# A fused cross-attention and transformer block, one batch element per core: the order of work, the normalisation's turns and the bias rows redone

## The diff under test

Much of the program is reordered, and PSUM banks are placed anew. In parts:

- Layer 0: the value products of all five groups are one visit after the turn of the reciprocals; group 4 fills four row groups, with `wo0_tail` repeated four times. The eight products of zeros between the turns go; three of the six context-key blocks of part 0 stand there. Group 2's maximum is subtracted on VectorE, followed by one exponential and a sum on VectorE.
- Normalisation: `EPS` is folded into the aggregate as a second, constant half of the statistics; rows are scaled on VectorE and then turned by a transpose, the tail and the main singly, in place of a product with a scaled diagonal.
- Bias rows are broadcast to 128 partitions by a DMA and added on VectorE (the first on GpSimd), in place of a product with ones.
- Self-attention: query, key and value tails in one visit; values in three blocks (512, 512, 256), a bank each, in place of four; group 4 is divided on VectorE; value products of pair 0 stand ahead of turn 4; context keys stand between earlier turns.
- Second attention: two groups are subtracted on VectorE; scores of pair 0 stand ahead of the last query block; context values are split in halves; output 0 in two parts.
- Feed-forward: each of the five value blocks has a bank of its own; 8 products of zeros in place of 10.
- Loads: all tails and both parts of `wk2` go ahead of the three main weights of self-attention.

```diff
-WARM_UP, WARM_TURNS, WARM_AFTER_A2 = 6, 4, 10
-SUBTRACTED = ((0, 1), (0, 3))
+WARM_UP, WARM_AFTER_A2 = 6, 8
+SUBTRACTED = ((0, 1), (0, 2), (0, 3), (2, 1), (2, 3))
+BY_VECTOR = ((1, 4),)
...
-            heads0((0, 1, 2))
             turn_reciprocals()
-            heads0((3, 4)).then_inc(*fills("AV", 0, 0))
+            heads0()
...
             def turn_normalised(k):
-                products(bank("LTT", k)[:, 0:TOK], [(z[:, k, MAIN:], scaling[:, :])]).then_inc(*fills("LTT", k))
-                products(bank("LT", k)[:, 0:TOK], [(z[:, k, 0:MAIN], scaling[:, :])]).then_inc(*fills("LT", k))
+                pe.wait_ge(z_done, 2 * k + 2)
+                nc.tensor.transpose(bank("LT", k)[:, 0:TOK], z[:, k, 0:MAIN], ident).then_inc(*fills("LT", k))
...
+            def divide(a, g):
+                nc.vector.tensor_tensor(p, p, recip[:, a, g, :].unsqueeze(2).broadcast_to([128, 4, keys]), ALU.mult).then_inc(divided[a], 1)
...
             def normalise(k):
-                nc.vector.bn_stats(stats[:, k, :], x).then_inc(stats_done, 1)
+                nc.vector.bn_stats(stats[:, k, 0:6], x).then_inc(stats_done, 1)
...
-                nc.vector.tensor_scalar(ve[:, k, :], mv[:, k, 1:2], EPS, None, ALU.add).then_inc(stats_done, 1)
-                nc.vector.tensor_scalar(z[:, k, 0:MAIN], x[:, 0:MAIN], mv[:, k, 0:1], None, ALU.subtract)
+                nc.vector.tensor_scalar(centred[:, k, MAIN:], x[:, MAIN:], mv[:, k, 0:1], None, ALU.subtract)
+                nc.vector.tensor_scalar(centred[:, k, 0:MAIN], x[:, 0:MAIN], mv[:, k, 0:1], None, ALU.subtract).then_inc(centred_done, 1)
+                nc.vector.tensor_tensor(xb[:, k + 1, :], x, bias[:, k + 1, :], ALU.add).then_inc(*drains("OUT", k))
                 dve.wait_ge(rstd_done, k + 1)
-                nc.vector.tensor_scalar(scaling[:, :], ident, rstd[:, k, :], None, ALU.mult).then_inc(z_done, 1)
-                nc.vector.tensor_copy(xb[:, k + 1, :], x).then_inc(*drains("OUT", k))
+                nc.vector.tensor_scalar(z[:, k, MAIN:]..., centred[:, k, MAIN:]..., rstd[:, k, :], None, ALU.mult).then_inc(z_done, 1)
+                nc.vector.tensor_scalar(z[:, k, 0:MAIN], centred[:, k, 0:MAIN], rstd[:, k, :], None, ALU.mult).then_inc(z_done, 1)
...
+            for c in range(FB):
+                mains(WFF, bank(f"F{c}"), 0, 128 * c, True).then_inc(*fills(f"F{c}"))
```

More of the change, by code:

```diff
@@ L22 @@
 VN = [(0, 512), (512, 512), (1024, 256)]
-V1N = INNER // 4
 EPS = 1e-5
@@ L336, in residual @@
                 free("OUT", k)
[L337 to L345, removed]
-                dst, wo = bank("OUT", a)[:, 0:DIM], wo1 if a == 1 else wo2
-                if pair == 0:
-                    pe.wait_ge(ld_wo1 if a == 1 else ld_wo2, 16)
-                blocks = pair_blocks(pair)
-                pe.wait_ge(*is_drained("AV", a, pair))
-                done = products(dst, [(oT[:, m, :], wo[:, m, :]) for m in blocks], False, blocks[-1] == MB - 1)
-                if blocks[-1] == MB - 1:
-                    done.then_inc(*fills("OUT", a))
+                nc.tensor.matmul(bank("OUT", k)[:, 0:DIM], ident, xb[:, k, :], start=True, stop=False)
@@ L355, in context_keys, with output @@
+            def output(k, pair, blocks=None):
+                blocks, wo = pair_blocks(pair) if blocks is None else blocks, wo1 if k == 1 else wo2
+                for m in blocks:
+                    done = nc.tensor.matmul(bank("OUT", k)[:, 0:DIM], oT[:, m, :], wo[:, m, :], start=False, stop=(m == MB - 1))
+                if pair == PAIRS - 1:
+                    done.then_inc(*fills("OUT", k))
             def context_keys(blocks):
                 for m in blocks:
-                    part = m // len(K2_PARTS[0])
+                    part = int(m not in K2_PARTS[0])
@@ L364, in context_keys, with context_values @@
                         done.then_inc(*fills("K2", part))
-            def context_values(n):
+            def context_values(n, chunks=(0, 1)):
                 col, width = VN[n]
-                free("V2", n)
-                pe.wait_ge(ld_wv2, 16)
-                products(bank("V2", n)[0:CTX, 0:width], [(ctxT[:, c, 0:CTX], wv2[:, c, col:col + width]) for c in range(2)]).then_inc(*fills("V2", n))
+                for c in chunks:
+                    done = nc.tensor.matmul(bank("V2", n)[0:CTX, 0:width], ctxT[:, c, 0:CTX], wv2[:, c, col:col + width], start=(c == 0), stop=(c == 1))
+                    if c == 1:
+                        done.then_inc(*fills("V2", n))
@@ L377, in turn_normalised, with tail_product, tails_of_self @@
-                products(bank("LT", k)[:, 0:TOK], [(z[:, k, 0:MAIN], scaling[:, :])]).then_inc(*fills("LT", k))
+                nc.tensor.transpose(bank("LT", k)[:, 0:TOK], z[:, k, 0:MAIN], ident).then_inc(*fills("LT", k))
+            def tail_product(dst, n, rows, weights, start):
+                nc.tensor.matmul(dst[:, n * TOK:n * TOK + TOK], weights[rows, :], ntail[rows, :], start=start, stop=False)
+            def tails_of_self():
+                pe.wait_ge(*is_drained("LTT", 0))
+                for w in (WQ1, WK1, WV1):
+                    pe.wait_ge(ld_tail[w], 16 * TAIL_LOADS[w])
+                for n in range(4):
+                    free("P", n)
+                for m in range(4):
+                    for n in range(4):
+                        tail_product(bank("P", n), m, row_group(n), tails_1[:, 128 * m:128 * m + 128], m == 0)
+                free("P", 4)
+                for n in range(3):
+                    free("V1", n)
+                for m in range(4):
+                    tail_product(bank("P", 4), m, row_group(0), tails_1[:, 512 + 128 * m:640 + 128 * m], m == 0)
+                    if m < 3:
+                        _, width = VN[m]
+                        rows = row_group(m + 1)
+                        nc.tensor.matmul(bank("V1", m)[:, 0:width], ntail[rows, :], tails_1[rows, 512:512 + width], start=True, stop=False)
@@ L395, in qk_mains @@
-            def qk_mains(n):
-                kind, first, count, _, _ = QK_TILES[n]
-                w = WQ1 if kind == "Q" else WK1
-                pe.wait_ge(*is_drained("LT", 0))
-                pe.wait_ge(ld_w1[w], 16)
-                for m in range(count):
-                    done = mains(w, bank("P", n), m, 128 * (first + m), m == count - 1)
-                done.then_inc(*fills("P", n))
-            def ten_tails(w, layer, name, weights):
-                pe.wait_ge(*is_drained("LTT", layer))
-                pe.wait_ge(ld_tail[w], 16 * TAIL_LOADS[w])
+            def qk_mains(n):
+                at, total_blocks = 0, sum(count for _, _, count in P_RUNS[n])
+                for kind, first, count in P_RUNS[n]:
+                    for m in range(first, first + count):
+                        done = mains(WQ1 if kind == "Q" else WK1, bank("P", n), at, 128 * m, at == total_blocks - 1)
+                        at += 1
+                done.then_inc(*fills("P", n))
@@ L494, in _ @@
+            context_keys(range(6, 8))
             turn(1, 1)
+            context_keys(range(8, 10))
             turn(1, 2)
-            context_keys(range(5, 6))
             turn(1, 3)
-            context_keys(range(6, 7))
-            turn(1, 4)
-            residual(1)
-            for pair in range(PAIRS):
-                heads(1, pair)
-            for pair in range(PAIRS):
-                output(1, pair)
-            context_keys(range(7, MB))
+            residual(1)
+            pe.wait_ge(*is_drained("T", 1, 1))
@@ new lines, in _ @@
+            pe.wait_ge(*is_drained("T", 1, 0))
+            pe.wait_ge(*is_drained("V1", 0))
+            free("AV", 1, 0)
+            heads(1, 0)
+            turn(1, 4)
+            pe.wait_ge(*is_drained("T", 1, 3))
+            pe.wait_ge(*is_drained("T", 1, 2))
+            pe.wait_ge(*is_drained("V1", 1))
+            free("AV", 1, 1)
+            heads(1, 1)
+            pe.wait_ge(*is_drained("T", 1, 4))
+            pe.wait_ge(*is_drained("V1", 2))
+            free("AV", 1, 2)
+            heads(1, 2)
@@ L506, in _ @@
+            pe.wait_ge(*is_drained("AV", 1, 0))
+            pe.wait_ge(ld_wo1, 16)
+            output(1, 0)
+            pe.wait_ge(*is_drained("AV", 1, 1))
+            output(1, 1)
+            pe.wait_ge(*is_drained("AV", 1, 2))
+            output(1, 2)
+            free("V2", 2)
+            pe.wait_ge(ld_wv2, 16)
             context_values(2)
+            free("V2", 0)
+            context_values(0, (0,))
+            turn_normalised_tail(1)
             turn_normalised(1)
-            ten_tails(WQ2, 1, "Q2", tails_q2)
@@ L510, in _ @@
-            for n in range(len(TEN_TILES)):
-                ten_mains(WQ2, 1, "Q2", n, 0)
-            for pair in range(PAIRS):
-                scores(2, pair)
-            context_values(0)
+            q2_tails()
+            pe.wait_ge(*is_drained("LT", 1))
+            pe.wait_ge(ld_w1[WQ2], 16)
+            q2_mains(0)
+            q2_mains(1)
+            q2_mains(2)
```

(73 more changed lines are left out.)

418 lines of the change are left out of this document (222 added, 196 removed).

## The program it belongs to

```python
# layer 0: 20 heads of 8
q = heads(x @ wq0); k = heads(ctx @ wk0); v = heads(ctx @ wv0)
x = merge(softmax(q k^T / sqrt(8)) v) @ wo0 + bo0 + x
# layer 1: 20 heads of 64
n = layer_norm(x, ln1_g, ln1_b)
x = x + attention(n, n,   a1_wq, a1_wk, a1_wv, a1_wo, a1_bo)   # 128 keys
n = layer_norm(x, ln2_g, ln2_b)
x = x + attention(n, ctx, a2_wq, a2_wk, a2_wv, a2_wo, a2_bo)   # 77 keys
n = layer_norm(x, ln3_g, ln3_b)
a, gate = split(n @ ff_w1 + ff_b1, 2)
x = (a * gelu(gate)) @ ff_w2 + ff_b2 + x
```

## Where the time went without the edit

| | |
|---|---|
| time, median of 3 runs | 77.81 us (77.64 to 79.1) |
| span of the profiled execution, slowest core | 76.1 us (cores: 74.9 to 76.1) |
| granted TensorE clock, every core | 1.000 |
| PE busy / PEld | 68.9 us (91%) / 59.5 us (78%) |
| DVE / ACT / POOL busy | 32.5 / 34.4 / 15.4 us |
| chain that ended last | PE 76%, ACT 12%, DVE 6% |

### Its profile

One profiled execution on the slowest core, in us unless ns is written; L12 is line 12 of the kernel. 1 busy time (PEld: TensorE's weight loads), 2 busy tenths in 40 slices (PEclk: granted clock), 3 DMA queues, 4 the chain that ended last, 5 costly groups with the idle time before them and its releaser, 6 DMA issues.

```text
span 76.1 us, 1730 instructions; the slowest of 8 cores (74.9 to 76.1 us)
## 1 busy us (share of the span) xinstructions
PE 68.9 (91%) x648; PEld 59.5 (78%) x648; DVE 32.5 (43%) x92; ACT 34.4 (45%) x141; POOL 15.4 (20%) x23
## 2 busy tenths in 40 slices
PE   4999869997989999996999998999989998999970
PEld 4998469967979998574999996998346997988960
DVE  2005797704620377989300073249557000460350
ACT  0602499520032339899037013127998638401700
POOL 7990000000200002559300020000554300020000
DMA  0899899999899999998500000000000000000001
GB/s 11 216 184 282 237 305 294 324 278 307 249 309 368 300 274 242 278 257 255 152 11 9 0 0 0 0 9 0 0 0 0 0 0 9 0 0 0 0 0 43
DMA packets 6713, 9.89 MB, mean 130 GB/s; under 512 B 721, under 2 KB 5041, under 8 KB 6706
## 3 DMA queue, kind: packets, MB, share of 16 engines
q1 hardware_dynamic: 6512, 9.60, 43.9%
q10 hardware_dynamic: 194, 0.20, 1.2%
HBM read 9.71 MB, written 0.08 MB: 129 GB/s over the span
## 4 chain that ended last, share of the span: by engine, by line
PE 76%; ACT 12%; DVE 6%; issue 2%; POOL 1%; DVEq 0%
PE bank L251 26%; PE bank L380 13%; ACT probs L562 11%; PE bank L261 9%; PE bank L298 7%; PE bank L330 6%; PE bank L286 4%; PE bank L309 3%; PE bank L412 2%; DVE nmax L669 2%; PE bank L392 2%; PE bank L541 2%; DVE ntail L755 2%; PE bank L268 1%; POOL probs L844 1%
## 5 line engine op out<-in xcount | busy, mean ns | idle before, releaser
L562 ACT ACTIVATE probs<-bank,nmax 128x77 f32<-128x77 f32 (+1 forms) x52 | 16.9, 368 | 4.5 <-DVE nmax L669 4.5
L844 POOL TENSOR_TENSOR probs<-probs,recip 128x512 f32<-128x512 f32 (+1 forms) x10 | 8.6, 869 | 22.4 <-DVE recip L688 22.4
L562 ACT ACTIVATION_READ_ACCUMULATOR probs<-bank,nmax 128x1 f32 x52 | 12.1, 233 | 0.0
L380 PE MATMUL bank<-nT,w 128*128 128x128 f32 x80 | 10.0, 280 | 0.0
L298 PE MATMUL bank<-second,probs 128*77 128x128 f32 (+1 forms) x60 | 8.6, 276 | 1.2 <-ACT probs L562 0.8
L298 PEld LDWEIGHTS bank<-second,probs 128*77 128x77 f32 (+1 forms) x60 | 6.9, 146 | 3.6 <-issue 3.2
L380 PEld LDWEIGHTS bank<-nT,w 128*128 128x128 f32 x80 | 9.2, 192 | 0.5
L669 DVE TENSOR_REDUCE nmax<-bank 128x4 f32<-128x308 f32 (+3 forms) x17 | 7.7, 495 | 3.2 <-PE bank L286 2.5
L261 PE MATMUL bank<-zeros 128*128 128x128 f32 x48 | 7.4, 315 | 1.1 <-DVE zeros L655 1.1
L261 PEld LDWEIGHTS bank<-zeros 128*128 128x128 f32 x48 | 6.9, 226 | 1.1 <-DVE zeros L655 1.1
L848 POOL TENSOR_TENSOR rstd<-ve,half 128x1 f32<-128x1 f32 x3 | 1.7, 551 | 28.7 <-DVE ve L742 28.7
(11 more groups left out here) (99 smaller groups left out, 96.9 us busy)
## 6 DMA issues: line engine op xcount, KB each, us to landing
w<-in_w SPq DMA_DIRECT2D x5, 640.0 KB, 8.3
wo<-in_wo SPq DMA_DIRECT2D x2, 800.0 KB, 12.6
wk<-in_wk SPq DMA_DIRECT2D x2, 640.0 KB, 8.8
wv<-in_wv SPq DMA_DIRECT2D x1, 1280.0 KB, 17.0
w<-in_w SPq DMA_DIRECT2D x1, 400.0 KB, 7.5
second<-in_second SPq DMA_DIRECT2D x1, 384.0 KB, 5.8
first_k<-in_first_k SPq DMA_DIRECT2D x2, 128.0 KB, 3.3
tails_qk<-in_tails SPq DMA_DIRECT2D x4, 64.0 KB, 5.9
```

What stands on the lines that cost most here:

```text
L380: return nc.tensor.matmul(dst[:, n * TOK:n * TOK + TOK], w1[:, w, col:col + 128], nT[:, :], start=False, stop=last)
L562: done = nc.scalar.activation(probs[:, g, c], bank("S", a, tile)[:, j * keys:j * keys + keys], ACT.Exp, bias=nmax[:, a, g, first + j:first ...
L844: nc.gpsimd.tensor_tensor(p, p, recip[:, a, g, :].unsqueeze(2).broadcast_to([128, 4, keys]), ALU.mult).then_inc(norm_done, 1)
```

## Measured

The edit saved 4.9% of the run time.

The changed kernel takes 74.65 us (median of 4, 73.68 to 75.97) against 77.88 us before; the ratio is 0.951, interval 0.943 to 0.959. On a second chip it was 74.45 against 77.93 us, ratio 0.947 (0.940 to 0.954). The profiled execution took 73.68 us with a span of 71.9 us on its slowest core, where the kernel before had 76.1. On the chip of the first four experiments every kernel, the one before too (80.14 us), had a lowered clock in mid-run (in the four traces 0.81 from about 30 us on, to about 36 us on core 0 and 45 us on core 4), so those four are judged by stretches of core 0 outside it.

The account below looks back on a forecast made before the run. TensorE was taken to bound most of the span, ScalarE's exponentials both layer 1 softmaxes. Terms 0.4 + 1.2 + 0.3 + 1.4 - 0.4 + 1.2 + 0.5 = 4.6 us, 77.8 to about 73.2, taken as 73.5; range 71.8 to 75.8.

Parts of the forecast that it names:

- Layer 0, 0.4 us earlier: Layer 0: context keys replace sixteen records of zeros, VectorE gets another subtraction and sum; heads end about 0.4 us earlier.
- Normalisations, 0.4 us each and 0.3 us for fewer zeros: Three normalisations: no added epsilon, one transpose record, tail first; 1.2 us saved, 0.3 more where four zero records go.
- Value tails ahead of the first scores, 0.4 us: Self-attention: value tails put before the first scores were to cost 0.4 us.
- Self-attention, 1.4 us: Self-attention after the last exponentials: the output was to be ready for its statistics 1.4 us sooner than the former 8.6.
- its first reason: Self-attention's end: the last group divided on VectorE, named first among the reasons for 1.4 us less.
- Second attention, 1.2 us: Second attention: two groups lose about 0.8 us of ScalarE each, VectorE takes over half back, scores start 0.5 us earlier.
- Feed-forward, 0.5 us: Feed-forward's end: gated blocks ready singly shrink the 1.44 us of last products and their waits by 0.5 us.
- Loads would not be waited for: Loads: another order with 0.3 MB more, but the first main weights are wanted only at about 22 us.
- The way to the other side, half a clock in one stage: TensorE, with fewer zeros and more short waits, at half clock through one stage: some 5 us back, ending near 79 us.

Follow-up runs that it names:

- the first four experiments: Changed kernel with one part undone in each: self-attention's end, second attention's exponentials, normalisation's turn, or load order; 76.98 to 78.37 us on the disturbed chip.

## Looking back

### Why the prediction held, and where its steps did not

**The main cause.** The kernel is faster, 74.65 us from 77.88, because TensorE, which is busy for 90% of the span, has less to do on the path, and because the softmaxes of layer 1 make it wait less. TensorE's busy time fell by 4.3 us and the slowest span by 4.2 us. That its records count one for one is shown by runs. With the eight products of zeros (1.78 us of records) put back between layer 0's turns, layer 0 took 1.79 us longer and the kernel 76.26 us, where it took 74.45 without them on the same chip. With one product of 0.27 us added at each of three outputs, the stretches grew by 0.26 to 0.28 us each. With ScalarE's exponentials of the second attention as before, that stretch took 1.33 us longer. With the normalised rows turned by a product again, each of three normalisations took 0.26 us longer. The value products of layer 0, made in one visit, gave about 1 us by the timelines; no run put them back. Together this is more than the gain, since other parts of the change cost time: three blocks of context keys moved into layer 0 (1.25 us of records), the first turn there waits 0.9 us longer for ScalarE, the value tails moved into the first tail visit (0.49 us), and in the second attention the rest of the change cost 0.46 us net.

**The forecast was** 73.5 us in a range of 71.8 to 75.8, faster by over 2% with a chance of 0.87. The time lies in the range, 1.15 us above the likeliest value. Term by term:

- *Layer 0, 0.4 us earlier: wrong in size and in its reasons.* It was held that context keys would take the place of the removed zeros and that VectorE's longer queue would take back nearly all the rest. From first scores to statistics the stretch fell by 0.87 us on core 0, in three parts. From the first scores to the first turn it grew by 0.90 us (2.79 to 3.69): TensorE waits 1.00 us for ScalarE's copy of the query tail, which now stands behind the first group's exponentials. From the first turn to the value products it fell by 0.57 us (4.66 to 4.09): zeros and a bias product go (2.05 us of records), context keys (1.25 us) and the turn of the reciprocals (0.22 us) come. From the value products to the output it fell by 1.20 us (2.91 to 1.71): they are one visit now, without the turn of the reciprocals within it, and the eight records of the last group take 0.26 us where sixteen took 1.02. Neither the first part nor the last was in the forecast, and in no part does the chain wait for VectorE's new work. The wait, in the changed kernel on core 0:

```profile
9.36 0.78 PE L289 MATMUL bank<-k_tail,q_tail 32*128 32x308 f32 x2 [1.00 <-ACT q_tail L694]
```

- *The start of the scores: not in the forecast, and no gain by itself.* The first scores come 0.57 us earlier on the mean of eight cores, since fewer products stand ahead of them (0.18 us on the second chip). The kernel before with that order alone had its scores 0.57 us earlier too, but took 78.59 us, ratio 1.007, because the first turn came 0.91 us later behind them, by the same wait for the query tail's copy. So this part of the change costs about 0.3 us in the changed kernel as well. The early scores with the copy ahead of the exponentials were not tried.
- *The bias rows: left out of the sum, and not free.* As a load of 320 KB in place of 2.5 KB they land late on some cores. TensorE waited 0.59 us for the sum with the bias row on one core of the changed kernel's first trace, 0.95, 0.50 and 0.50 us on three of the second, and 1.49 us on the slowest core of the run with products added at the outputs. With the first scores taking 1.41 us in place of 0.80 on some cores, this is why layer 0 takes 10.34 to 11.88 us from core to core, where it took 11.20 to 11.37 before. No run put that load earlier.
- *Normalisations, 0.4 us each and 0.3 us for fewer zeros: mis-sized.* The three stretches gave 0.16, 0.33 and 0.29 us, the fewer zeros included: 0.78 us for the 1.5 expected. Up to the tail's copy the forecast held: 0.48, 0.43 and 0.49 us were gained there. But the tail products start 0.32, 0.10 and 0.20 us later behind that copy than before. The chain that ended last puts this down to no wait for an engine or a load (0.46, 0.14 and 0.24 us of issue time, where it had 0.14, 0.04 and 0.04); its cause stays open. The form of the turn is worth 0.26 us each.
- *Value tails ahead of the first scores, 0.4 us: right,* 0.49 us.
- *Self-attention, 1.4 us: right in size, wrong in its first reason.* It fell by 1.24 us. Division on VectorE and the later turn of the last group are 0.31 us of it, by the run that put both back (16.80 to 17.11 us). The rest is read from the chains and was not tried singly: behind the last exponential, two blocks of context keys (1.11 us), a wait of 0.8 us for a reciprocal and a copy, and a bias product of 0.27 us are gone, while one more turn (0.6 us) came in. The chain of the kernel before:

```profile
35.43 0.18 DVE recip L688
35.61 0.59 DVE probs_t L714
...
36.24 0.69 PE bank L251 x4
36.92 0.44 PE bank L298 x4
37.36 0.42 PE bank L251 x4
37.78 0.44 PE bank L298 x4
38.22 0.55 PE bank L251 x4
```

- *Second attention, 1.2 us: right in size,* 0.45 us in the projections and 0.87 us in the stretch itself. Two groups' exponentials are more than the whole of the 0.87: with them as before, the stretch took 15.95 us, where it took 15.49 before the change.
- *Feed-forward, 0.5 us: 0.34 us,* of which the missing bias product is 0.27 by the run that added one. The 1.44 us of last products became 1.37, so the single banks gave next to nothing.
- *Loads would not be waited for: wrong on some cores.* It was held that the main weights are wanted only at about 22 us and would be there. On the slowest core the load issued at 13.3 us landed at 23.25 us, and the way from the first main product to the first scores took 3.42 us in place of 2.93. Issuing the main weights earlier moved the wait to the tail weights (1.5 us on one core).
- *The way to the other side, half a clock in one stage: it happens, and is smaller.* It was priced at 5 us, for eight microseconds of records at half speed; eight counted at full speed would add eight. In the traces TensorE goes to half clock just behind the first normalisation, near 20 us, for some 3 us, and the tail products take 3.66 us in place of 2.02. In 8 of 64 core executions of the changed kernel the mean clock was 0.977, as in the traced ones. Five of eight executions had such a core: they took 74.45 to 75.97 us, the others 73.40 to 74.11. In those five the slowest core was 0.3 to 1.3 us longer than the slowest with a full clock beside it. Without these cores the median of 74.65 us would be about 74.0 us, an estimate from the spans of the other cores in the same four executions, so this is some 0.7 us of the 1.0 us that lies between the 4.2 us that the traced span fell and the 3.2 us that the median fell. The rest are waits for loads and late starts on single cores.

The sum of terms was 4.6 us. The stretches of one core give 4.06 us and the earlier first scores 0.57 us, 4.63 together. That the sum is right is luck: layer 0 with its start gave 1.44 us, 1.0 more than forecast, and the normalisations 0.7 less.

**Open:** what lets the clock fall. TensorE was busy 0.93 of the 2 us ahead of it, and a core with much the same idleness kept its clock. Five products of zeros in that gap cost nothing but left one such core execution in 32; zeros further back left 3 in 40, and products added at the outputs 3 in 32. None of these counts settles it. Open too is what costs the 0.46 us in the second attention.

### What to carry to other kernels

Where TensorE is busy nine tenths of the span, count its records on the chain: a product of zeros or a bias row by a product of ones costs its full length (0.11 and 0.13 us a record here), unless it fills a gap in which TensorE waits anyway, where five products cost nothing. Fill such gaps with work that has to be done somewhere, and see first what the filler or an earlier start would have to wait for: here the scores started 0.57 us earlier, and the next step came 0.3 us later, as a small copy stood behind long work in another engine's queue. A bias row spread over all partitions by a load takes a product off TensorE but is a larger load (here 2.5 KB became 320 KB), and its first use may wait for it. When a median moves less than the spans of the traces, look at the clock of every core in every execution, not only in the profiled one.

### What the runs showed of the hardware

- TensorE's granted clock fell from 1.00 to 0.50, that is from 2.4 to 1.2 GHz, on single cores of an execution in which the others stayed at 1.00, after a stretch with TensorE busy 0.93 of 2 us, with no stop over 0.72 us in it. The Trainium skill, "TensorE: Matmul & The Clock Gate", section "What's actually happening", names these two levels and says that the number of slow products before the first rise differs from run to run of the same kernel. The trace agrees on the levels in this episode: full windows within it show 0.50. On another chip full windows read 0.81, so the two are not all that occurs. It agrees on the start too: on the second chip's trace the eight records of the first scores took 1.41 us on two cores and 0.80 us on the other six, while the row of the granted clock reads 1.00 on both kinds.
- A 128x128 float32 transpose is one record and a product of the same size two; with both turns of the normalised rows as transposes each normalisation was 0.26 us shorter, though VectorE does one more scaling.
- Attention 2's stretch repeats within 0.02 us across cores and chips (15.48 to 15.50 us on eight cores before, 14.61 to 14.63 us in the traces that leave it alone). The other stretches without waits for loads mostly do so within 0.05 us, but single cores differ by more: the third normalisation took 2.79 us in place of 2.63 on two cores of one trace.
